# Token front regrouped into four parts of 32 sequences, both layers in one stream

### Which function is being tuned?

```python
def tok(input_ids, item_emb, pos_emb, ...):
    x = item_emb[input_ids] + pos_emb[None, :, :]
    x = _ln(x, ln0_w, ln0_b)
    for l in range(L):                                   # L = 2
        f = jnp.fft.rfft(x, axis=1, norm='ortho')
        w = (cw[l, :, :, 0] + 1j * cw[l, :, :, 1])[None]
        y = jnp.fft.irfft(f * w, n=seq_len, axis=1, norm='ortho')
        x = _ln(y + x, fln_w[l], fln_b[l])
        h = gelu(jnp.einsum('bsh,hf->bsf', x, d1_w[l]) + d1_b[l])   # 64 -> 256
        h = jnp.einsum('bsf,fh->bsh', h, d2_w[l]) + d2_b[l]         # 256 -> 64
        x = _ln(h + x, iln_w[l], iln_b[l])
    return x
```

### Which lines change?

The front is cut into four parts of 32 sequences. Convolutions of a part and layer, each followed by its 8 feed-forward tiles, run in the order given by ORDER (layer, part), in one block with one pipeline. A convolution step covers 8 channels, with four 32-column tiles of the TensorE array side by side, in both layers; the products are 16 a step and the transposes 4, and all copies are on ScalarE. The Toeplitz matrices are loaded for each part and layer (128 loads; it was 48), with 8 slots in place of 5. The writing of normalised rows moves from ScalarE (16 activations of 64 columns) to VectorE (2 operations of 1024 columns a pair). The convolution's input and output hold two parts in place of the whole batch.

```diff
-HALF_PAIRS = NB // EIGHT // 2
 ROW_SLOTS = 2
 SUPER = 2 * EIGHT
 SUPERS = NB // SUPER
 MAIN = 25
 BLOCKS = 2 * SUPER
 MOVED = BLOCKS - MAIN
-TOEP_SLOTS = 5
-CONV_STEPS = HID // CH
-SECOND_HALF = SEQ_TILES // 2 - 1
-FIRST_GATHERS = SUPERS // 2 * MAIN
+TOEP_SLOTS = 8
+CONV_LOADS = HID // CH
+PART = 32
+PARTS = NB // PART
+PART_TILES = PART // SEQ_TILE
+PART_PAIRS = PART // EIGHT
+PART_GROUPS = PART // SUPER
+CONV_STEPS = CONV_LOADS // 2
+ORDER = ((0, 0), (0, 1), (1, 0), (1, 1), (0, 2), (0, 3), (1, 2), (1, 3))
+TILES = PART_TILES * len(ORDER)
 AHEAD = 10
-NORMAL_AFTER = (1, 3, 6, 9, 12)
-APPLY_AFTER = (0, 2, 5, 8, 11)
+NORMAL_BEFORE = {0: (4,), 2: (5,), 5: (6,), 8: (7,), 16: (8, 9), 24: (10, 11), 32: (12, 13), 34: (14,), 37: (15,)}
+APPLY_BEFORE = {0: (4,), 2: (5,), 5: (6,), 8: (7,), 24: (8, 9, 10, 11), 32: (12, 13), 34: (14,), 37: (15,)}
+MOVE_AFTER = {23: (2, 3), 39: (4, 5), 71: (6,), 87: (7,)}
...
-                at_least(pool, self.applied, BLOCKS * (group - ROW_SLOTS + 1))
+                at_least(pool, self.applied, 2 * (group - ROW_SLOTS + 1))
...
-    def apply(self, act, G, pair):
-
-        slot, k = pair // 2 % ROW_SLOTS, pair % 2
-        cols = k * GATHERS * HID
-        act.wait_ge(self.normal_ready, pair + 1)
-        for g in range(GATHERS):
-            b, par = pair * EIGHT + g // 2, g % 2
-            act.activation(G.bp[0:NJ, par * HID:(par + 1) * HID, b], self.rows[0:NJ, slot, cols + g * HID:cols + (g + 1) * HID],
-                           ACT.Identity, bias=self.shift[:, k, g:g + 1],
-                           scale=self.guess[:, k, g:g + 1]).then_inc(self.applied, 1)
+    def apply(self, dve, G, pair):
+
+        slot, k, part = pair // 2 % ROW_SLOTS, pair % 2, pair // PART_PAIRS
+        cols, b = k * GATHERS * HID, pair % PART_PAIRS * EIGHT
+        tokens = self.rows[0:NJ, slot, cols:cols + GATHERS * HID]
+        dve.tensor_tensor(grouped(tokens), grouped(tokens),
+                          self.guess[:, k, :].unsqueeze(2).to_broadcast([NJ, GATHERS, HID]), ALU.mult).then_inc(self.spread_out, 1)
+        dve.wait_ge(self.normal_ready, pair + 1)
+        dve.wait_ge(self.spread_out, pair + 1)
+        if part >= 2:
+            dve.wait_ge(self.conv_made, CONV_STEPS * (ORDER.index((1, part - 2)) + 1))
+        dve.tensor_tensor(G.bp[0:NJ, part % 2, :, b:b + EIGHT].rearrange("p (o c) b -> p b o c", o=2),
+                          tokens.rearrange("p (b o c) -> p b o c", o=2, c=HID),
+                          self.shift[:, k, :].rearrange("p (b o) -> p b o", o=2).unsqueeze(3).to_broadcast([NJ, EIGHT, 2, HID]),
+                          ALU.add).then_inc(self.applied, 1)
...
-                R.move(sp, 0)
                 sp.wait_ge(prep_copied, 4)
                 for l in range(LAYERS):
                     sp.dma_start(G.lag_dram[l], lag[:, l, :]).then_inc(prep_out, 16)
                 sp.dma_start(G.rise_dram, rise[:]).then_inc(prep_out, 16)
+                sp.wait_ge(prep_out, 16 * (LAYERS + 1))
+                R.move(sp, 0)
+                for t in range(TOEP_SLOTS):
+                    load_toeplitz(sp, G, t)
                 R.move(sp, 1)
-                sp.wait_ge(prep_out, 16 * (LAYERS + 1))
-                for t in range(TOEP_SLOTS):
-                    load_toeplitz(sp, G, 0, t)
-                for group in range(2, SUPERS // 2):
-                    R.move(sp, group)
 
             @block.gpsimd
             def _(pool):
                 pool.wait_ge(R.ids_here, 16)
-                R.gather(pool, G, 0, FIRST_GATHERS + AHEAD)
+                R.gather(pool, G, 0, PART_GROUPS * MAIN + AHEAD)
...
-                act.wait_ge(cleared, 1)
-                for pair in range(HALF_PAIRS):
-                    R.apply(act, G, pair)
-                    if pair == 2:
-                        ssm_on_scalar(act)
+                ssm_on_scalar(act)
 
             @block.vector
             def _(dve):
-                dve.memset(G.region[96:128, :], 1.0).then_inc(cleared, 1)
+                dve.memset(G.bp_top, 1.0).then_inc(cleared, 1)
...
+                dve.wait_ge(cleared, 1)
+                lags()
+                work = {0: (folds, ssm_on_vector[0]), 1: ssm_on_vector[1:3], 2: ssm_on_vector[3:4]}
+                for pair in range(PART_PAIRS):
                     R.normalise(dve, pair)
+                    R.apply(dve, G, pair)
...
+    layer, t, slot = ORDER[load // CONV_LOADS][0], load % CONV_LOADS, load % TOEP_SLOTS
...
+    def products(self, pe, G, q, u):
+
+        part, step = ORDER[q][1], q * CONV_STEPS + u
+        at_least(pe, self.held[u % 2], half(step, u % 2))
+        for side in range(2):
+            load = 2 * step + side
+            slot = load % TOEP_SLOTS
+            pe.wait_ge(G.toep_here[slot], 32 * (load // TOEP_SLOTS + 1))
             for par in range(2):
                 rows = NJ + 1 - par
-                for side in range(2):
-                    ch = 2 * pair + side
-                    mm = pe.matmul(self.banks[t % 2][quad(side), pair * SEQ:(pair + 1) * SEQ],
-                                   G.bp[0:rows, par * HID + CH * t + ch, b:b + n], G.toep[0:rows, slot, ch, par:par + SEQ],
-                                   start=(par == 0), stop=(par == 1), skip_group_check=True)
+                for ch in range(CH):
+                    mm = pe.matmul(self.banks[u % 2][ch * PART:(ch + 1) * PART, side * SEQ:(side + 1) * SEQ],
+                                   G.bp[0:rows, part % 2, par * HID + 2 * CH * u + CH * side + ch, :],
+                                   G.toep[0:rows, slot, ch, par:par + SEQ], start=(par == 0), stop=(par == 1),
+                                   skip_group_check=True)
         mm.then_inc(self.made, 1)
...
+    def hold(self, act, q, u):
+
+        step = q * CONV_STEPS + u
+        act.wait_ge(self.made, step + 1)
+        at_least(act, self.turned, step - 1)
+        act.activation(self.turning[:, u % 2, :], self.banks[u % 2][:, 0:2 * SEQ], ACT.Identity).then_inc(self.held[u % 2], 1)
+
+    def rows(self, act, G, q, u):
+
+        act.wait_ge(self.turned, q * CONV_STEPS + u + 1)
+        out = G.y[:, q % 2, :].rearrange("p (b o c) -> p o b c", o=2, c=HID)[:, :, :, 2 * CH * u:2 * CH * (u + 1)]
+        act.activation(out, self.banks[2 + u % 2][0:NJ, :].rearrange("p (o c b) -> p o b c", o=2, c=2 * CH),
+                       ACT.Identity).then_inc(self.out[u % 2], 1)
...
+                for load in range(TOEP_SLOTS, CONV_LOADS * len(ORDER)):
+                    sp.wait_ge(C.made, (load - TOEP_SLOTS) // 2 + 1)
+                    load_toeplitz(sp, G, load)
+                    for group in MOVE_AFTER.get(load, ()):
+                        R.move(sp, group)
...
+                def convolve(q):
+                    layer, part = ORDER[q]
+                    if layer == 0:
+                        pe.wait_ge(R.applied, PART_PAIRS * (part + 1))
+                    else:
+                        pe.wait_ge(back_done, PART_TILES * (ORDER.index((0, part)) + 1))
+                    at_least(pe, gelu_done, 4 * (PART_TILES * q - 1))
+                    C.on_tensor(pe, G, q)
+                convolve(0)
+                for s in range(NT + 5):
+                    if s % PART_TILES == PART_TILES - 1 and s < NT - 1:
+                        convolve((s + 1) // PART_TILES)
+                    step(s, s % 2)
 
...
+                for t in range(NT + 6):
+                    normal, apply = NORMAL_BEFORE.get(t, ()), APPLY_BEFORE.get(t, ())
+                    for pair in sorted(set(normal + apply)):
+                        if pair in normal:
                             R.normalise(dve, pair)
+                        if pair in apply:
+                            R.apply(dve, G, pair)
+                    step(t, t % 2)
...
-        region = sb("region", [128, PC * NB])
+        region = sb("region", [128, NB * NJ])
         G.region = region
-        G.bp = region[0:NJ + 1, :].rearrange("p (f b) -> p f b", b=NB)
         G.t_flat = region[:, 0:NB * NJ]
         G.t = G.t_flat.rearrange("p (b j) -> p b j", j=NJ)
         with ExitStack() as early:
-            y = early.enter_context(nc.sbuf_tensor("conv_out", [NJ, NB * PC], F32))
+            bp = early.enter_context(nc.sbuf_tensor("conv_in", [128, 2, PC * PART], F32))
+            G.bp = bp[0:NJ + 1, :, :].rearrange("p s (f b) -> p s f b", b=PART)
+            G.bp_top = bp[96:128, :, :]
+            y = early.enter_context(nc.sbuf_tensor("conv_out", [NJ, 2 * PART * PC], F32))
             G.y_flat = y[:, :]
-            G.y = G.y_flat.rearrange("p (b f) -> p b f", f=PC)
+            G.y = G.y_flat.rearrange("p (s f) -> p s f", s=2)
             G.toep = early.enter_context(nc.sbuf_tensor("toep", [NJ + 1, TOEP_SLOTS, CH, SEQ + 1], F32))
-            G.toep_here = [[ctx.enter_context(nc.semaphore(f"toep_here{layer}{i}")) for i in range(TOEP_SLOTS)]
-                           for layer in range(LAYERS)]
-            with ExitStack() as rows:
```

(221 more changed lines are left out.)

24 lines of the change are left out of this document (9 added, 15 removed).

### Where does the old version spend its time?

The page is one execution under the profiler, slowest core; times in us unless marked ns, Lnnn a source line. Parts: engine busy times, 40 slices in busy tenths (PEclk is TensorE's granted clock), DMA queues, the critical chain, the costliest instruction groups (busy, mean ns, idle before and its releaser), DMA issues. The chain is left out here.

```text
span 1552.2 us, 28476 instructions
## 1 busy us (share of the span) xinstructions
PE 1279.9 (82%) x9060; PEld 695.8 (45%) x9060; DVE 1015.6 (65%) x3300; ACT 893.8 (58%) x1625; POOL 442.6 (29%) x429
## 2 busy tenths in 40 slices
PE   1100857789979899978999969999799969999998
PEld 0100623364458344434666644444366634444443
DVE  6563389639942988865888834444366658888885
ACT  1333587727721677767888837777444335555554
POOL 7775777000000000002000024444355332223230
PEclk9999968899989999987999979999899969999999
DMA  2231611040011000011000001111000000000000
GB/s 70 50 65 25 160 35 31 6 121 15 1 39 55 1 2 1 1 40 46 2 2 2 2 11 45 48 48 49 19 1 0 0 1 22 28 21 28 21 27 28
DMA packets 59653, 45.45 MB, mean 29 GB/s; under 512 B 14468, under 2 KB 52529, under 8 KB 59414
## 3 DMA queue, kind: packets, MB, share of 16 engines
q1 hardware_dynamic: 53142, 37.42, 8.3%
q0 software_dynamic: 6400, 6.57, 2.5%
HBM read 27.21 MB, written 6.86 MB: 22 GB/s over the span
## 5 line engine op out<-in xcount | busy, mean ns | idle before, releaser
L484 POOL DMA_INDIRECT t_rows<-in_item_emb_dram,t_ids x200 | 196.5, 982 | 72.8 <-issue 59.7
L964 ACT ACTIVATE f_g<-f_pf,gelu_b 128x400 f32<-128x400 f32 x256 | 131.5, 595 | 21.1 <-PE f_pf L897 21.1
L1842 ACT ACTIVATE x_hm<-x_pf,x_b 128x512 f32<-128x512 f32 x100 | 68.8, 688 | 109.3 <-PE x_pf L1763 108.7
L546 ACT ACTIVATE region<-t_rows,t_shift,t_guess 100x64 f32<-100x64 f32 x256 | 87.2, 484 | 68.6 <-DVE t_shift L536 68.6
L1165 POOL TENSOR_TENSOR a_wbase<-a_wbase,ident 128x128 f32<-128x128 f32 x2 | 0.9, 450 | 433.7 <-DMA a_wbase<-in_r_base_dram 433.7
L897 PE MATMUL f_pf<-f_z,d1c 64*64 64x400 f32 x1024 | 104.9, 526 | 9.8 <-ACT f_z L972 9.8
L726 PE MATMUL f_pf<-toep,region 101*64 101x200 f32 (+1 forms) x512 | 55.6, 364 | 67.4 <-PEq L580 59.9
L1035 DVE BATCH_NORM_STATS2 f_stats<-conv_out 100x6 f32<-100x64 f32 x512 | 108.6, 220 | 0.1
L936 PE MATMUL f_pv<-f_g,d2c 128*64 128x400 f32 x512 | 104.0, 528 | 0.0
L1763 PE MATMUL x_pf<-x_xn,x_w1c 64*128 64x512 f32 x400 | 101.2, 625 | 0.0
L1770 PE MATMUL x_po<-x_hm,x_w 128*64 128x512 f32 x400 | 95.6, 599 | 0.1
(11 more groups left out here) (275 smaller groups left out, 3287.2 us busy)
## 6 DMA issues: line engine op xcount, KB each, us to landing
toep<-lag_kernels SPq DMA_DIRECT2D x48, 314.1 KB
out_dram<-x_outs SPq DMA_DIRECT2D x25, 256.0 KB, 2.0
r_wa<-expert_w SPq DMA_DIRECT2D x64, 64.5 KB, 1.8
r_wb<-expert_w SPq DMA_DIRECT2D x64, 64.5 KB, 1.8
t_rows<-in_item_emb_dram,t_ids POOLq DMA_INDIRECT x200, 2.4
expert_w<-in_r_w_dram SPq DMA_DIRECT2D x1, 2193.0 KB, 8.0
t_rows<-t_rows SPq DMA_DIRECT2D x56, 25.0 KB
toep<-rise SPq DMA_DIRECT2D x48, 3.1 KB
```

What stands on the lines that cost most here:

```text
L484: pool.indirect_dma_start(self.rows[:, slot, q * HID:(q + 1) * HID], None, G.dram["item_emb"], bass.IndirectOffsetOnAxis(ap=self.ids[:, i: ...
L546: act.activation(G.bp[0:NJ, par * HID:(par + 1) * HID, b], self.rows[0:NJ, slot, cols + g * HID:cols + (g + 1) * HID], ACT.Identity, bias= ...
L964: act.activation(g[:, n % 2, 2 * ck + par, :], pf[2 * ck + par][:, 0:COLS], ACT.Gelu, bias=G.gelu_b[:, layer, ck:ck + 1]).then_inc(gelu_do ...
L1842: act.activation(hm[:, 0, ck, :], pf[0][ck % 2][:, :], ACT.Relu, bias=b1[:, ck:ck + 1]).then_inc(relu0, 1)
```

### What were the times without the change?

| what | us |
|---|---|
| median of 3 runs (lowest to highest) | 1552.22 (1552.11 to 1552.92) |
| profiled execution: its own time / span of its trace | 1553.97 / 1552.2 |
| first and last start of layer 0's convolution products | 152.7 / 341.6 |
| first and last start of layer 1's convolution products | 443.0 / 501.5 |
| last start of a copy that writes the front's output | 691.1 |
| busy over the whole span: TensorE / VectorE / ScalarE / GpSimd | 1279.9 / 1015.6 / 893.8 / 442.6 |

### What was expected?

TensorE was taken to wait for the embedding until 152.7 us, then be nearly always busy, level with VectorE in tiles. Losses of 64 against a gain of 55, plus a few us, made about 13 more: 1565 us, between 1530 and 1605.

### Did it help?

Run time stayed within half a per cent, up by 0.4%.

| | before | changed |
|---|---|---|
| median of five executions, us | 1552.22 | 1559.32 |
| lowest to highest, us | 1551.52 to 1554.84 | 1557.25 to 1561.76 |
| ratio, 95% interval | | 1.004 (1.0028 to 1.0052) |
| profiled execution: own time / span, us | 1553.97 / 1552.2 | 1559.32 / 1557.5 |
| last start of a copy that writes the front's output, us | 691.1 | 695.3 |

The change made the kernel slower by about 7 us of the medians, or 6 by the ratio: 0.4%, small, but clear of the noise. The front ends 4.2 us later in the traces.

The account below looks back on a forecast made before the run.

Parts of the forecast that it names:

- The first convolution starts near 97 us, a gain of 55: Start of the front: the first convolution waits for 32 sequences, not 64, starting near 97 us instead of 152.7, gaining 55.
- A convolution step takes about 2.4 us, 154 us in all, 22 more than before: Convolutions: 64 steps of about 2.4 us, transposes included, make 154 us against about 132 for the three before, 22 more.
- Seven inner boundaries of 5 us, three such places gone, 22 more: Between parts: TensorE waits some 5 us for the next part's statistics at seven boundaries, three old places gone, 22 more.
- Five pairs stand between tiles on VectorE, about 20 more: Feed-forward tiles: pairs 5, 6, 7, 14 and 15 sit on full VectorE, each 2.4 us longer; about 20 us more.
- The narrow tiles overlap so well that a step takes 2.0 us: Convolutions, strongest faster case: 2.0 us steps, start at 90 us, pairs hidden, ending near 1530 us; faster had chance 0.32.
- waits on copies: At boundaries: waits for the convolution's own copies add a few us to the lost time.

### Why was the prediction right in its direction and wrong in its size?

The main cause of the outcome: the changed front brings each Toeplitz matrix in for each of four parts, 128 loads of 314 KB in place of 48, and the convolutions then wait for the loads that come while they run. With three quarters of each later load left out, the changed kernel took 1523.0 us in place of 1559.32 (ratios to the kernel before 0.981 and 1.004), and the same cut in the kernel before changed nothing (0.9996, 0.9987 to 1.0006). These 36 us turn an earlier start that would have paid into a loss of 7.

I forecast 1565 us, 13 us more than before; measured were 1559.32, 7 us more (ratio 1.004, 1.0028 to 1.0052). The direction and the range held; the size did not, since the forecast change was about twice the measured one. Three terms of the sum failed, and not all to the same side. The loads of the later parts were put at nothing, which made the convolutions 19 us too cheap. The boundaries and the pairs between tiles were 8 and 12 us too dear, and these two made the total too large. Term by term:

- "The first convolution starts near 97 us, a gain of 55": right. It starts at 94.0 us where it was 152.7, a gain of 58.7.
- "A convolution step takes about 2.4 us, 154 us in all, 22 more than before": the term with the missing cost. It measured 175.9 us against 135.1, 40.8 more. TensorE's own work was taken a little too dear: with three quarters of each later load left out, the eight convolutions took 143.9 us, 2.25 a step. What I left out is that a convolution finds only 8 of its 16 loads in the slots and fetches the rest while it runs. At the traced 220 GB/s a load of 314 KB takes about 1.5 us (an estimate), so the two of a step take 2.9 us, more than the step's own 2.2. The convolutions took 19.9 to 25.4 us each, where 17.6 to 20.3 were enough with the smaller loads. Of these 32 us, 18.5 were matmuls' idle time and 13.9 longer busy time of the same instructions, part of it at a lower granted clock. What the new transposes of layer 1, part of my sum, cost beside the full loads stays open: with three quarters of them left out the convolutions took 175.6 us in place of 175.9, but at a granted clock of 0.76 to 0.80 in layer 1; with the smaller loads the same cut gave 9.6 us.
- "Seven inner boundaries of 5 us, three such places gone, 22 more": too large. The time from the last copy to the first transpose of the next tile was 28.0 us in all against 14.1, 13.9 more: 3.3 us a boundary, with 4.9 only at the first. No run tests why it is 3.3 and not 5.
- "Five pairs stand between tiles on VectorE, about 20 more": the exposure was right and the net too large. With the statistics and small operations of the last 12 pairs left out the changed kernel took 1529.8 us, 30 less, of which 22.5 in the two stretches that hold the five pairs. But all feed-forward stretches together grew by only 8.2 us (398.1 against 389.9), since the old ones had paid for pairs as well. An estimate from the stretches: the two with the five pairs took 118.5 us, and two without took about 83, so the five cost about 35; the eight old ones cost about 26, which is 110.7 us less 15 tiles at the 95.7/17 of the next stretch. The same cut in the kernel before gained nothing (ratio 1.001, 1.000 to 1.002): there TensorE then waited 27.6 us for ScalarE, which wrote a pair's rows in 16 activations of 0.49 us.
- "The narrow tiles overlap so well that a step takes 2.0 us" (the way to 1530 us): seen only in part. With the smaller loads a step took 2.2 us, 17.6 us for 8, where one of layer 0 before took 2.3 to 2.4 (38.2 and 37.4 us for 16). That kernel shows what the larger way to a faster time was: the loads.

Four narrow tiles of 32 columns cost TensorE no more than two of 64 did. The products were busy for 112.3 us in 64 steps, 1.75 us a step, waits for loads and stretches at the lower clock among them, and for 1.55 us a step with the smaller loads at a clock of 1.00. Layer 0's products before were busy for 55.6 us in 32 steps, 1.74 us, for half the channels and twice the sequences. The Trainium skill ("TensorE: Matmul & The Clock Gate", Measured speedup vs the span model) gives a speedup of 2.38 for three column tiles of 32 columns side by side, that is, narrow tiles run together. This trace agrees as far as it goes, since four in place of two cost nothing.

The errors of -4, +19, -8 and -12 us (start, convolutions, boundaries, pairs), with 4 more that I had set aside for waits on copies and that did not show, leave 4 us at the front's end in place of 13; that the sum came out near the measured 7 is partly luck.

What stays open: how much of the first convolution's greater length (25.4 us, and 20.3 with the smaller loads, where the others took 17.6) belongs to the clock, which was granted at its lower level (0.50, 1.2 GHz) between 40 and 90 us, where TensorE was nearly idle, and 0.55 between 90 and 100. It was 0.62 between 110 and 121 us, near the end of that convolution; in the kernel without three of four transposes in layer 1, whose first convolution is the same, it was 1.00 there, and the convolution took 22.7 us. Open too are what held the loads at 220 GB/s with the DMA engines busy for only 0.70 of the time, and the 3 us between the shift of the front and that of the medians.

### What carries over to other kernels?

Cutting a batch into more parts multiplies the operands that are loaded for each part: multiply bytes by parts, subtract what the slots hold, and compare the rest at the bandwidth that the trace shows with the engine time of the stretch. When a stretch waits for loads, removing engine work from it may give nothing back, so test by shrinking the loads first. Do not add the waits of weight loads and of matmuls, which overlap; compare an engine's idle and its busy time over the stretch, and its granted clock, before and after a cut, since a cut can change the clock as well. Before calling a piece of work "exposed", ask which other engine is as full beside it.

### What did the runs show of the hardware?

Loads of 314 KB in rows of 804 bytes ran at about 220 GB/s with the DMA engines busy for 0.70 of the time (550 to 560 us), about 1.5 us each. The Trainium skill ("DMA: Bandwidth & Descriptors", Bandwidth) gives 138 GB/s for 64 KB and 341 GB/s for 1 MB, for copies that GpSimd issues; the measured rate of this size, from SyncE's queue, lies between the two. A VectorE operation of 1024 columns took 1.92 us when its output was scattered with a stride of 128 bytes and 1.22 us when it was not; 512 columns took 0.683 us into the convolution's input, four elements at a time, and 0.684 us into contiguous rows. The 256 products of one convolution were busy for 12.99 us at a granted clock of 1.00 and for 16.12 us at 0.76.
